# Taking out the idle products: 130 of 144 matrix products whose result nobody reads are removed from a mixed attention, alignment and expert kernel

## The chip, the cores and the metric

The kernel runs on one core of a Trainium2 chip. The time is the device time of one execution in microseconds, and the median of several executions is compared. Five engines work side by side and wait for one another by semaphores: TensorE (PE: matrix products and transposes, with the weight loads as PEld), VectorE (DVE), ScalarE (ACT), GpSimd (POOL) and SyncE (SP, which here issues DMA transfers).

## The reference

Two layers act on x, which is 4 sequences of 512 tokens with 128 features, beside a context of 4 x 77 x 128:

```python
x = x + tanh(g_xattn[0]) * L0_xattn(layernorm(x), ctx)   # 16 heads of 64, attention over 77 context tokens
x = x + tanh(g_ffn[0])   * L0_ffn(layernorm(x))          # 16 experts, 2 chosen per token, and shared experts
x = x + tanh(g_xattn[1]) * L1_xattn(ctx, layernorm(x))   # time warping: distances, cost, backtracking, aligned rows
x = x + tanh(g_ffn[1])   * L1_ffn(layernorm(x))          # 8 experts of 512, 2 chosen per token
```

L1_xattn builds the 77 x 512 matrix of distances between context rows and tokens, accumulates the cheapest path cost through it, walks the path back, and adds to each token the context rows that the path assigns to it. Both expert layers compute logits of the normalised tokens, choose two experts per token, and sum the weighted expert outputs.

## The kernel before

Every engine has one program, written out by hand in order; only semaphores tie them together. All tokens stay in on-chip memory as X (16 tiles of 128 x 128), and TensorE's program goes through the stages in the order of the reference: preparation of the context (to about 50 us), attention (to 137), routing and expert units of layer 0 (to 251), the distance matrix (to 275), the accumulation and the backtracking on VectorE (to 350), the aligned rows (to 364), routing of layer 1 (to 378), its experts (to the end).

The stages meet in normalisations. VectorE computes statistics of X (L741 to L776) and, with ScalarE, the normalised tiles Y (L779, L1361); TensorE then transposes Y (L1783 in layer 0, L1878 before the distances, L1955 in layer 1), ScalarE copies the transposes, and TensorE forms the gate's logits from them (L1639, 16 or 8 columns wide). VectorE's routing starts when all logits of layer 0 are there (L905). Expert products are split in three for precision, 512 columns each (L1717, L1718, L1721).

Around the alignment, TensorE turns the found path positions (L1929) once VectorE has written them (L1172 is the last step); VectorE and ScalarE make four masks (L1196), TensorE multiplies context rows by them (L1938) and transposes the result (L1946), and VectorE adds it to X.

`warm(n, k)` (L1625) puts n products of the identity matrix by itself, 128 x 128, into a bank of the accumulation memory where nothing is kept. It waits for no semaphore and signals none; the instructions behind it in TensorE's program start after it. Its products are 32-bit, and each appears in the trace as two records of L1629. Nine calls stand in TensorE's program: 14 at the start, 30 after the transposes of the attention's result, 4 and 6 around the transposition of layer 0's routing weights, 12 before the distances, 24 and 20 around L1929, 34 before layer 1's transposes.

Of the kernel before, what the change touches and what calls it, by code (L numbers as in the profile page):

```python
# [66 lines left out]
def build(nc, a, out, stage=9):  # L67
    ctx = ExitStack()
    with ctx:
# [222 lines left out]
        def bank(k, n=512, parts=P, lo=0):  # L292
            return PS[0:parts, k, lo:lo + n]
# [110 lines left out]
        def experts(p):  # L404
            return max(p - B, 0)
# [50 lines left out]
        def _(sp):  # L456
# [40 lines left out]
            for p in range(B + E0 // 2, len(UNITS0)):  # L497
                _, b, q = UNITS0[p]
                k = p - B - E0 // 2
                if k >= ROWS_AHEAD:  # L500
                    sp.wait_ge(scaled0, experts(p) - ROWS_AHEAD + 1)
                for h in range(2):
                    sp.dma_start(weight_rows[k % ROWS_AHEAD][F0 * h:F0 * h + F0, :],
                                 comb_rows0[2 * LO * b + 2 * q + h, :].partition_broadcast(F0)
                                 ).then_inc(row_in[k % ROWS_AHEAD], 16)
# [213 lines left out]
        def _(v):  # L719
# [273 lines left out]
            for p in range(B, len(UNITS0)):  # L993
                _, b, q = UNITS0[p]
                weighted_unit(p)
                if p > B + 1 and p + 1 < len(UNITS0):
                    glu_unit(p + 1)
                if b and q == 0:
                    block_done(b - 1)
                glu_low(p)  # L1000
# [333 lines left out]
        def _(s):  # L1334
# [224 lines left out]
            for m, (_, _, w_lo) in enumerate(FC_WORDS):  # L1559
                s.wait_ge(fc_rest, m + 1)  # L1560
                s.activation(w_lo, bank(3 + m % 4), ACT.Copy).then_inc(fc_lo, 1)
# [43 lines left out]
        def _(pe):  # L1605
# [4 lines left out]
            def t_set(k, src, ready, after=None):  # L1610

                for g in range(4):
                    n = 4 * k + g
                    if n > 1:
                        pe.wait_ge(t_evac, n - 1)
                    for w in range(4 * g, 4 * g + 4):
                        ready(w)
                        ins = pe.transpose(bank(g % 2, P, lo=P * (w % 4)), src[:, w, :], ident[:, :])
                    ins.then_inc(t_done, 1)
                    if after and g:  # L1620
                        after(g - 1)
                if after:
                    after(3)

            def warm(n, k=7):  # L1625


                for _ in range(n):
                    pe.matmul(bank(k, P), ident[:, :], ident[:, :], start=True, stop=True)  # L1629
# [14 lines left out]
            def transpose_comb(src, n, into=7):  # L1644
                for q in range(4):
                    ins = pe.transpose(bank(into, P, n, P * q), src[:, n * q:n * q + n], ident[:, :])
                ins.then_inc(combT_done, 1)
# [125 lines left out]
            attention(B - 1, True)  # L1773
            pe.wait_ge(pv_free, 1 + B)
            t_set(T_X1, T2, lambda w: None)
            warm(30)


            logits0 = logits(T_E0, T1, cols[:, NROWS:NROWS + E0], E0)
# [8 lines left out]
            def up_unit0(p):  # L1788
                kind, b, q = UNITS0[p]
                if p >= 3:  # L1790
                    pe.wait_ge(glu0, p - 2)
                x_hi, x_lo = (x[:, 4 * b:4 * b + 4, :].rearrange("p w n -> p (w n)") for x in (x0_hi, x0_lo))
                w1_hi, w1_lo, w3_hi, w3_lo = (
                    (x[:, 2 * q:2 * q + 2, :].rearrange("p e i -> p (e i)") if kind == "expert" else shared[:, :])
                    for x, shared in ((we1_hi, ws1_hi), (we1_lo, ws1_lo), (we3_hi, ws3_hi), (we3_lo, ws3_lo)))
                if kind == "shared":
                    pe.wait_ge(t_hi, b + 1)
                    pe.wait_ge(x0_lo_done, b + 1)
                split_product(bank(3 + p % 3), w3_hi, w3_lo, x_hi, x_lo)
                split_product(bank(p % 3), w1_hi, w1_lo, x_hi, x_lo).then_inc(up0, 1)  # L1800

            def down_unit0(p):
                kind, b, q = UNITS0[p]
                g_hi, g_lo = glu_hi[:, p % 3, :], glu_lo[:, p % 3, :]
                if kind == "shared":
                    if b == 1:
                        pe.wait_ge(route, 2)
                    if b > 1:
                        pe.wait_ge(shared_out, b - 1)
                    pe.wait_ge(glu_lo_done, p + 1)  # L1810
                    split_product(bank(6 + b % 2), ws2_hi[:, :], ws2_lo[:, :], g_hi, g_lo).then_inc(down0, 1)
                    return
                if q == 0:
                    if b:
                        pe.wait_ge(comb_out, b)
                        pe.wait_ge(acc0, b)
                    else:
                        pe.wait_ge(be2_split, 2)
                    routed = combT[:, N * b:N * b + N]
                    pe.matmul(bank(6), be2_lo[:, :], routed, start=True, stop=False)  # L1820
                    pe.matmul(bank(6), be2_hi[:, :], routed, start=False, stop=False)
                pe.wait_ge(glu_lo_done, p + 1)
                split_product(bank(6), we2_hi[:, q, :], we2_lo[:, q, :], g_hi, g_lo, start=False, stop=(q == E0 // 2 - 1)
                              ).then_inc(down0, 1)

            def spread0(p):
                _, b, q = UNITS0[p]
                if p == B:
                    pe.wait_ge(comb_lo, 1)
                else:  # L1830
                    pe.wait_ge(scaled0, experts(p))
                pe.matmul(bank(7), sel0[:, q, :], combT[:, N * b:N * b + N], start=True, stop=True).then_inc(cb0, 1)
# [5 lines left out]
            for p in range(len(UNITS0)):  # L1838
                if p + 2 < len(UNITS0):
                    up_unit0(p + 2)  # L1840
                if p == B:
                    pe.wait_ge(shared_out, B)
                    warm(4, 6)
                    pe.wait_ge(sel_ready, 9)
                    pe.wait_ge(route, R_COMB0)
                    transpose_comb(comb, P)
                    transpose_comb(comb, P, 6)
                    spread0(p)
                    pe.wait_ge(comb_full, 1)
                    warm(6, 6)  # L1850
                if p >= B and experts(p + 1) < E0 // 2:
                    spread0(p + 1)
                down_unit0(p)
# [7 lines left out]
            def context_squares(k):  # L1861
                lo, hi = COST_BANKS[k]
                for b in range(B):
                    pe.matmul(PS[C * b:C * b + C, 2 + k, 0:(hi - lo) * S], ones[:, :],
                              csq[:, b, :].unsqueeze(1).to_broadcast([P, hi - lo, S]), start=True, stop=False)

            for k in range(5):
                context_squares(k)
            warm(12)

            for g in range(4):
                if g < 2:
# [48 lines left out]
                pe.matmul(bank(3 + m % 4), minus_one[:, :], w_hi, start=False, stop=True).then_inc(fc_rest, 1)  # L1921

            pe.wait_ge(back, NR - 7)
            warm(24)
            pe.wait_ge(unskewed, 3)
            by_side = ident[:, :].rearrange("p (b d k) -> p b d k", b=B, d=2)
            for n, (x, d) in enumerate(((rows_up[:, 0:S], 0), (rows_down[:, 0:S], 1),
# [1 line left out]
                ins = pe.matmul(bank(2, B * G16, S, lo=B * G16 * n).rearrange("p (b k) -> p b k", b=B), x,  # L1929
                                by_side[:, :, d, :], start=True, stop=True)  # L1930
            ins.then_inc(vcol_done, 1)
            warm(20)

            for b in range(B):
                pe.wait_ge(mask_done, b + 1)
# [5 lines left out]
            for k in range(4):  # L1941
# [3 lines left out]
                    tokens = aligned.rearrange("p (n w) -> p w n", w=W)[:, w, :]  # L1945
                    ins = pe.transpose(bank(k % 2, P, lo=P * (w % 4)), tokens, ident[:, :])  # L1946
                ins.then_inc(al_turned, 1)
            warm(34)


            logits1 = logits(T_E1, T2, wg1[:, :], E1)
# [95 lines left out]
```

## Time and profile before

| | |
|---|---|
| median of three timed runs | 577.03 us |
| the three runs | 573.18, 577.03, 578.87 us |
| the profiled execution, its time | 570.5 us |
| its span, first to last instruction | 568.8 us |
| what lies around the span | 1.7 us |
| mean granted clock of TensorE | 0.944 of full speed |
| TensorE, VectorE, ScalarE, GpSimd busy | 86%, 75%, 62%, 17% |

A busy share is a mean over the whole span. The stages have different limits, so the table only tells that no engine is idle for long over all; which wait ends last is read stage by stage.

### The profile page before, as it was taken

The numbers are of one execution on the slowest core, as the hardware profiler recorded it, in microseconds if no ns is written. First come the engines' busy times: TensorE is split into PE (matmuls) and PEld (weight loads), VectorE is DVE, ScalarE is ACT, GpSimd is POOL, SyncE is SP. The second block draws the span as 40 slices with busy tenths as digits, with TensorE's granted clock in tenths as the row PEclk, the third lists the DMA queues.
The fourth block names the chain that finished last, engine by engine and source line by source line (L and its number), as shares of the span: only waits on it lengthen the run. The fifth ranks groups of instructions, "written<-read, shape, count | busy, mean of one in ns | idle before, by whom it ended". The sixth has DMA issues, their size and how long they took to land.

```text
span 568.8 us, 8675 instructions
## 1 busy us (share of the span) xinstructions
PE 489.2 (86%) x2723; PEld 381.7 (67%) x2723; DVE 429.0 (75%) x1111; ACT 350.3 (62%) x627; POOL 94.2 (17%) x152
## 2 busy tenths in 40 slices
PE   4987799998988999979928208988999999999996
PEld 4646687876856777745914108776888888888885
DVE  2676997973897988877578987597787767677676
ACT  1667554554564655533467101278899999999994
POOL 8057823405480000000000000040000000000000
PEclk8899999999899999999859757999999999999999
DMA  8500000026002033300000000002200111111002
GB/s 250 113 2 1 0 1 0 0 97 199 1 2 92 22 120 111 109 11 2 28 21 1 1 1 0 1 2 75 83 0 20 37 57 45 48 53 39 1 0 75
DMA packets 18820, 24.48 MB, mean 43 GB/s; under 512 B 6508, under 2 KB 9376, under 8 KB 18528
## 3 DMA queue, kind: packets, MB, share of 16 engines
q1 hardware_dynamic: 17327, 21.09, 12.4%
q10 hardware_dynamic: 1456, 2.95, 1.5%
q8 instruction: 19, 0.31, 0.2%
q14 instruction: 18, 0.14, 0.1%
HBM read 21.93 MB, written 1.44 MB: 41 GB/s over the span
## 4 chain that ended last, share of the span: by engine, by line
PE 63%; DVE 24%; ACT 5%; issue 3%; POOL 2%; DMA 2%; ACTq 2%; DVEq 0%
PE PS L1717 14%; PE PS L1721 13%; PE PS L1718 13%; PE PS L1754 6%; PE PS L1629 5%; PE PS L1743 2%; POOL A_lo L594 2%; DVE R L1160 2%; ACTq L1546 2%; PE PS L1680 2%; DVE glu_lo L889 2%; DVE R L1040 2%; DMA cn<-in_ctx 2%; DVE A L872 1%; ACT A L1474 1%
## 5 line engine op out<-in xcount | busy, mean ns | idle before, releaser
L1214 DVE TENSOR_TENSOR gelu_lo<-R,gelu_hi 128x512 fp32r<-128x512 f32 x128 | 88.6, 693 | 45.3 <-ACT gelu_hi L1584 41.7
L1578 ACT ACTIVATE R<-PS,b1c 128x512 f32<-128x512 f32 x128 | 88.2, 689 | 8.2 <-PE PS L1721 3.1
L1584 ACT ACTIVATE gelu_hi<-R 128x512 fp32r<-128x512 f32 x128 | 81.0, 633 | 4.1
L1629 PE MATMUL PS<-ident 128*128 128x128 f32 x288 | 37.7, 295 | 28.6 <-DVE R L1160 27.1
L1629 PEld LDWEIGHTS PS<-ident 128*128 128x128 f32 x288 | 36.8, 210 | 30.2 <-DVE R L1160 27.7
L1717 PE MATMUL PS<-gelu_hi,fc_lo 128*128 128x512 f32 x128 | 51.5, 402 | 2.8 <-DVE gelu_lo L1214 2.7
L1717 PE MATMUL PS<-x_hi,fc_lo 128*128 128x512 f32 (+1 forms) x128 | 51.0, 398 | 0.1
L1721 PE MATMUL PS<-x_hi,fc_hi 128*128 128x512 f32 (+1 forms) x128 | 50.4, 393 | 0.4 <-DVE T L1231 0.4
L1721 PE MATMUL PS<-gelu_hi,fc_hi 128*128 128x512 f32 x128 | 50.4, 393 | 0.0
L1718 PE MATMUL PS<-gelu_lo,fc_hi 128*128 128x512 f32 x128 | 50.2, 392 | 0.0
L1718 PE MATMUL PS<-x_lo,fc_hi 128*128 128x512 f32 (+1 forms) x128 | 49.9, 390 | 0.0
L1474 ACT ACTIVATE A<-PS,cols 128x512 f32<-128x512 f32 x36 | 24.8, 688 | 29.6 <-PE PS L1721 29.5
L1415 ACT ACTIVATE R<-PS 128x512 f32<-128x512 f32 x32 | 17.4, 595 | 38.4 <-PE PS L1743 38.4
L1754 PE MATMUL PS<-R,Bs 128*128 128x384 f32 (+3 forms) x160 | 36.2, 381 | 1.8 <-ACT R L1418 1.8
L1754 PEld LDWEIGHTS PS<-R,Bs 128*128 128x128 f32 (+1 forms) x160 | 24.3, 191 | 11.8 <-issue 1.2
L872 DVE SCALAR_TENSOR_TENSOR A<-PS,cols,A 128x512 f32<-128x512 f32 x36 | 26.8, 748 | 6.9 <-ACT A L1474 6.2
L1717 PEld LDWEIGHTS PS<-gelu_hi,fc_lo 128*128 128x128 f32 x128 | 24.0, 187 | 9.9 <-DVE gelu_lo L1214 4.8
L1485 ACT ACTIVATE glu_hi<-A 128x512 fp32r<-128x512 f32 x36 | 22.6, 629 | 9.7 <-DVE A L885 8.2
L1721 PEld LDWEIGHTS PS<-x_hi,fc_hi 128*128 128x128 f32 x128 | 23.9, 187 | 6.9 <-DVE T L1231 0.8
L1920 PE MATMUL PS<-R,ident 128*128 128x512 f32 x32 | 18.3, 657 | 11.7 <-ACT fc_hi L1555 10.2
L1721 PEld LDWEIGHTS PS<-gelu_hi,fc_hi 128*128 128x128 f32 x128 | 24.1, 188 | 5.8
L1718 PEld LDWEIGHTS PS<-x_lo,fc_hi 128*128 128x128 f32 x128 | 24.0, 188 | 5.5
(379 smaller groups left out, 1114.5 us busy)
## 6 DMA issues: line engine op xcount, KB each, us to landing
Y<-comb_rows SPq DMA_DIRECT2D x48, 128.0 KB, 2.8
we<-comb_rows SPq DMA_DIRECT2D x18, 256.0 KB, 3.2
R<-in_L_ffn_fc_w SPq DMA_DIRECT2D x1, 2048.0 KB, 9.2
we<-in_L_ffn_We SPq DMA_DIRECT2D x3, 512.0 KB, 7.6
sel_words<-comb_rows SPq DMA_DIRECT2D x6, 256.0 KB, 3.2
X<-in_x ACTq DMA_DIRECT2D x1, 1024.0 KB, 5.7
R<-in_L_xattn_Wkv ACTq DMA_DIRECT2D x1, 1024.0 KB, 8.2
out<-X SPq DMA_DIRECT2D x4, 256.0 KB, 2.6
```

What stands on the lines that cost most here:

```text
L872: v.scalar_tensor_tensor(out=glu[:, p % 3, :], in0=bank(3 + p % 3), scalar=col("be3", q) if kind == "expert" else col("bs3"), in1=silu[:, ...
L1214: v.tensor_tensor(gelu_lo[:, u % 4, :], gelu[:, u % 4, :], gelu_hi[:, u % 4, :].bitcast(F32), ALU.subtract).then_inc(gelu_lo_done, 1)
L1474: s.activation(silu[:, p % 3, :], bank(p % 3), ACT.Silu, bias=col("be1", q) if kind == "expert" else col("bs1")).then_inc(silu0, 1)
L1485: s.activation(glu_hi[:, p % 3, :], glu[:, p % 3, :], ACT.Copy).then_inc(glu_hi_done, 1)
L1578: s.activation(gelu[:, u % 4, :], bank(u % 4), ACT.Gelu_apprx_tanh, bias=b1c[:, u:u + 1]).then_inc(gelu1, 1)
L1584: s.activation(gelu_hi[:, u % 4, :], gelu[:, u % 4, :], ACT.Copy).then_inc(gelu_hi_done, 1)
L1629: pe.matmul(bank(k, P), ident[:, :], ident[:, :], start=True, stop=True)
L1717: pe.matmul(dst, w_lo, x_hi, start=start, stop=False)
L1718: pe.matmul(dst, w_hi, x_lo, start=False, stop=False)
L1721: return pe.matmul(dst, w_hi, x_hi, start=False, stop=stop)
L1754: ins = pe.matmul(bank(6, P * (hi - lo), lo=P * lo), Bs[0:kc, q, :], PT[0:kc, q, P * lo:P * hi], start=(q == 0), stop=(q == len(KC) - 1))
L1920: pe.matmul(bank(3 + m % 4), ident[:, :], w, start=True, stop=False)
```

## The change

All calls of `warm` but the first are removed: 130 of 144 products. The wait for the backtracking (`back`) that stood ahead of the 24 products stays. The programs of the other engines are unchanged, and TensorE's real instructions keep their order.

```diff
             t_set(T_X1, T2, lambda w: None)
-            warm(30)
...
                 if p == B:
                     pe.wait_ge(shared_out, B)
-                    warm(4, 6)
                     pe.wait_ge(sel_ready, 9)
...
                     pe.wait_ge(comb_full, 1)
-                    warm(6, 6)
...
                 context_squares(k)
-            warm(12)
...
             pe.wait_ge(back, NR - 7)
-            warm(24)
             pe.wait_ge(unskewed, 3)
...
             ins.then_inc(vcol_done, 1)
-            warm(20)
...
                 ins.then_inc(al_turned, 1)
-            warm(34)
```

## Rows read from the trace of the kernel before

**Rows 1.** The page: granted clock in 40 slices, and the chain that ended last.

```profile
PEclk8899999999899999999859757999999999999999
...
PE 63%; DVE 24%; ACT 5%; issue 3%; POOL 2%; DMA 2%; ACTq 2%; DVEq 0%
```

**Rows 2.** Stretches: us, length, busy (records) by engine, PEclk, DMA share, GB/s.

```profile
140.00:153.00 13.00, 12.97 (x111) 12.24 (x109) 12.22 (x45) 5.66 (x12) 5.93 (x5) 1.00 0.00 1
153.00:156.40 3.40, 3.40 (x10) 2.72 (x10) 2.40 (x7) 2.10 (x4) 3.28 (x4) 0.50 0.00 0
279.30:285.10 5.80, 5.80 (x28) 5.73 (x28) 3.71 (x26) 0.00 (x0) 0.00 (x0) 0.50 0.20 57
295.30:299.80 4.50, 4.45 (x7) 2.23 (x8) 3.90 (x31) 4.50 (x10) 0.00 (x0) 0.50 0.00 2
317.00:320.20 3.20, 0.00 (x0) 0.00 (x0) 3.20 (x6) 0.60 (x1) 0.00 (x0) 1.00 0.00 0
344.00:347.60 3.60, 3.55 (x17) 3.55 (x17) 3.02 (x29) 0.00 (x0) 0.00 (x0) 0.51 0.00 0
```

**Rows 3.** Timeline, 140 to 155 us: start, length, engine, line, operation [idle before].

```profile
140.09 6.86 PE L1629 MATMUL PS<-ident 128*128 128x128 f32 x60
...
146.41 2.91 DVE L779 TENSOR_SCALAR Y<-X,lnw 128x128 f32<-128x128 f32 x11
...
146.81 2.89 PE L1783 MATMUL PS<-ident,Y 128*128 128x128 f32 x16
...
149.54 3.68 PE L1639 MATMUL PS<-cols,T 128*128 128x16 f32 x32
...
153.35 0.42 DVE L905 TENSOR_REDUCE R<-PS 128x16 f32<-128x256 f32 x1 [0.55 <-PE PS L1639]
...
154.06 0.63 PE L1721 MATMUL PS<-x_hi,ws_hi 128*128 128x512 f32 x1
...
154.48 0.63 PE L1717 MATMUL PS<-x_hi,ws_lo 128*128 128x512 f32 x1
```

**Rows 4.** Timeline, TensorE near 171 to 176 us and 258 to 262 us.

```profile
170.73 1.05 PE L1629 MATMUL PS<-ident 128*128 128x128 f32 x8
...
174.96 1.50 PE L1629 MATMUL PS<-ident 128*128 128x128 f32 x12
...
257.79 2.94 PE L1629 MATMUL PS<-ident 128*128 128x128 f32 x24
...
260.58 1.37 PE L1878 MATMUL PS<-ident,Y 128*128 128x128 f32 x8
```

**Rows 5.** Timeline, 344 to 360 us, TensorE and VectorE.

```profile
344.05 7.28 PE L1629 MATMUL PS<-ident 128*128 128x128 f32 x48 [27.07 <-DVE R L1160]
...
349.73 0.19 DVE L1172 COPY R<-R 128x47 f32<-128x47 f32 x1
...
351.17 0.70 PE L1929 MATMUL PS<-ident,R 128*77 128x64 f32 x8
...
354.06 2.25 DVE L1196 TENSOR_SCALAR R<-R,span 77x512 f32<-77x512 f32 x4 [0.86 <-ACT R L1564]
...
356.23 3.60 PE L1938 MATMUL PS<-R,cn 77*128 77x512 f32 x8
```

**Rows 6.** Timeline, 363 to 375 us, TensorE and VectorE.

```profile
363.29 7.76 PE L1629 MATMUL PS<-ident 128*128 128x128 f32 x68
...
369.92 2.91 DVE L779 TENSOR_SCALAR Y<-X,lnw 128x128 f32<-128x128 f32 x11
...
370.88 2.33 PE L1955 MATMUL PS<-ident,Y 128*128 128x128 f32 x16
...
373.05 1.85 PE L1639 MATMUL PS<-wg,T 128*128 128x8 f32 x16
```

**Rows 7.** Stretches of layer 1's experts, columns as in rows 2.

```profile
378.20:400.00 21.80, 18.55 (x78) 13.47 (x78) 16.16 (x37) 15.49 (x26) 1.26 (x1) 1.00 0.27 76
400.00:550.00 150.00, 150.00 (x650) 121.68 (x650) 110.15 (x165) 141.86 (x216) 0.00 (x0) 1.00 0.10 33
```

## The prediction

> **What bounds the kernel now.** I read the page first: TensorE carries 63% of the chain that ended last, VectorE 24% [rows 1]. That is a mean over unlike stages, so the next view is the row of TensorE's granted clock: it is at full speed nearly everywhere, with a dip in the eleventh slice and another through slices 20 to 25 [rows 1]. Then come the stretches. From about 400 us to the end the layer-1 experts keep TensorE busy without a gap, 650 products in 150 us or 0.23 us each [rows 7]; nothing in that stage changes unless the clock does. The change acts before that, where TensorE waits for VectorE: the two normalisations, the routing, the backtracking and the masks. There the removed products do no work for the output. Their only effects are on the clock, and on the time at which TensorE is free for the next real product.
>
> **What the clock does, by rows.** The column PEclk is 1.00 at 2.4 GHz and 0.50 at 1.2 GHz. It stayed at 2.4 GHz from 140 to 153 us, through the 60 records of the removed thirty products (140.09, 6.86 us) and the transposes [rows 2, 3]. It fell at 153.0, after 3.5 us of products only 16 columns wide (L1639, from 149.54), and came back at 156.4 under 512-column products that had all run slow. In the backtracking TensorE had nothing from 317 on; the clock was 1.00 for the next 3.2 us, and when TensorE next worked, at 344, it was down. When dense work resumed, the low clock lasted a further 3.4 us (153.0 to 156.4), 4.5 us (295.3 to 299.8) and 3.6 us (344.0 to 347.6) [rows 2]. So the clock was lost both in an idle stretch and under thin work, and each loss made the first 3.4 to 4.5 us of the next dense work slow. Thin work that starts slow has no such end: the 5.8 us of single-column products from 279.3 on stayed slow throughout.
>
> What slow costs: a product limited by its weight load takes 3.68/32 = 0.115 us at full clock (L1639) [rows 3] and 5.8/27, about 0.21 us, at 1.2 GHz (28 records in 5.8 us, of which one is shared with its neighbour stretch) [rows 2]. A 512-column product takes 0.42 us slow (154.06 to 154.48) [rows 3] against 0.23 us [rows 7].
>
> **Part A, thirty products before layer 0's transposes.** VectorE's normalisation hides them: its last step, L779, starts at 146.41, TensorE's first transpose of Y at 146.81, the idle products having ended just before [rows 3]. Removing them frees 0.1 us at most and leaves TensorE idle for some 6.6 us (140.1 to 146.8); after the idle stretch that began at 317 the clock was down, though that one was longer (to 344). I take the clock as lost here. So the transposes start slow. No row shows a 128-column transpose at 1.2 GHz. Lower bound: VectorE sets their pace, +0. Upper bound: twice the 2.33 us of sixteen back to back [rows 6], 4.7 us, +1.8. I take 3.8 us, +0.9. The gate's 32 records then run at 0.21 instead of 0.115: +3.0. VectorE idles 0.55 us for exactly these products (L905) [rows 3], and everything of the routing is behind it, so this delay passes through. The shared experts start slow in both versions (153.0 to 156.4 is slow now); in the new one the low stretch may last a few microseconds more, mostly under VectorE's routing: +0.3. Sum **+4.2 us**, between +2 and +7.
>
> **Part B, four and six products around the transposed routing weights.** They start at 170.73 (1.05 us) and 174.96 (1.50 us) [rows 4]. TensorE waits there for VectorE and ScalarE anyway, so as work they cost nothing. Without them, of 6.7 us only some 2 us hold products, in three pieces. Whether that loses the clock no row decides: no stretch at 2.4 GHz in this trace has been as thin without falling. If it falls, the first experts run slow for 3.4 to 6 us and lose half of it, since TensorE is full from there. Bounds 0 and +3; I take **+1.0**.
>
> **Part C, twelve products before the cost matrix.** They fill 257.79 to 260.73; the next work is the transposes at 260.58 [rows 4]. Without them there is an idle gap of 2.8 us, in which an idle TensorE was still granted 2.4 GHz after 317, then transposes with gaps. If the clock falls, the products that build the cost matrix, on the chain, run slow for up to 4 us. Bounds 0 and +3; **+0.9**.
>
> **Part D, twenty-four and twenty products around the aligned rows.** These are partly on the path. VectorE has the rows ready at 349.92 (L1172), yet TensorE is busy with the first group (from 344.05, 48 records over 7.28 us) and the real product L1929 starts at 351.17 [rows 5]: 1.2 us late. Removed, L1929 starts at about 350.0, slow, and takes 1.3 instead of 0.7 us: -0.5 net. The second group also overruns: VectorE's four masks take from 354.06 in steps of 0.56, so the first is ready at 354.6, but L1938 starts at 356.23 and takes 3.60 for eight records, 0.43 us each [rows 5]. Without the group it starts 1.6 us earlier, slow, at 0.86 us a record, or 6.9 us if the clock never came back. By the low stretches above it comes back after 3.4 to 6.8 us of this dense work. The end then lies between 0.0 and 1.7 us after the present one before the 0.5 is taken off: +0.4. The 16 transposes behind it add 0.3. Sum **+0.7**; if the clock came back at once it would be -2.6, at worst +2.5.
>
> **Part E, thirty-four products before layer 1's gate.** VectorE starts Y2 at 369.92, so its first tile is ready at 370.2, while L1955 starts at 370.88 [rows 6]: 0.65 us is gained. But the gap is again about 6.8 us (363.4 to 370.2), so everything is slow: sixteen transposes 3.8 instead of 2.33 us (+1.5, less 0.65), two groups of 16 gate records at +1.5 each (L1639 takes 1.85 us for 16) [rows 6], and between them six 512-column products at +0.19 each, +1.2. That is +5.1 at 378.2. Then the experts run slow for another 4 to 7 us and lose 2 to 3.5, against the 3.2 us that TensorE idles between 378.2 and 400 (18.55 busy of 21.8) [rows 7]. Part of those waits is for VectorE's routing, which is itself late, so the cover is not whole: +0.9. Sum **+6.0**, between +2.5 (clock back during the transposes) and +9.
>
> **The sum.** 4.2 + 1.0 + 0.9 + 0.7 + 6.0 = 12.8 us on the profiled execution of 570.5: 583.3. That execution is faster than all three timed ones, whose median is 577.03, and from which I see no rows; some of them may already hold a longer low stretch at 344 or 153, so I carry 11 of the 12.8 over: **588 us**. With all terms at their lower ends (2 + 0 + 0 - 2.6 + 2.5) it would be 579, at their upper ends (7 + 3 + 3 + 2.5 + 9) 601.
>
> **A rule beside the rows.** The trace has the price of a low start in many places, above. The Trainium skill, "TensorE: Matmul & The Clock Gate", Part 1, says that the penalty of a ramp is below 1% of a typical kernel's span, and that one should not model it closely. By that rule the change would stay within one per cent. The same page, in the section on HAM oscillation, says that the penalty is paid anew after each long gap instead of once, and this kernel's trace agrees that the clock falls more than once, at 153 and again after 320.2. The first of the two is the second rival below.
>
> **Rivals.** *The idle products were the burden.* Where they overrun (1.2 us at 350, 1.6 at 354.6, 0.65 at 370.2), removal frees 3.4 us. If TensorE at half clock stayed hidden under VectorE and ScalarE, the kernel would be faster, about 573.6 us. It decides once all slow stretches together cost less than 3.4 us. Against it: the gate's 32 records alone cost 3.0, and VectorE is shown waiting for them. Chance 0.06; about a third of it would be more than 1% faster. *Few ramps, mostly covered.* The clock comes back within the transposes of L1783 and L1955, and does not fall in the short gaps. Then A is +2 to +3, E is +2.5, B and C nothing, D +0.5: about +6 and 583 us. For it: transposes are steady work and the removed products, of the same width, brought the clock back at 347.6. Against it: sixteen transposes fill less than 4 us, and then gate products follow that lost the clock at 153. Chance 0.22. *Thin stretches fall too.* In B and C the clock falls each time, and the experts at 178 and at 378 each begin with a long low stretch: A 7, B 3, C 2.5, D 2, E 8, less 2.5 as above, about +20, 597 us. Chance 0.17. *The forecast,* two certain losses and half of the doubtful ones, 585 to 592: chance 0.55.
>
> **How the numbers follow.** About 1% is what a measurement of this kernel can tell from no change, so 571.3 to 582.8 counts as the same. The first rival gives 0.02 faster and 0.04 the same; the second, centred on 583, is split, 0.12 the same and 0.10 slower; of the forecast 0.02 is below the bound. Faster 0.02, the same 0.18, slower 0.80. The range runs from the low end, 579, which takes in most of the second rival, to 598, which takes in most of the third; it leaves out the first and the tails.
>
> **What the new profile would show.** The granted clock at 0.50 from about 146 until past 157, and from about 370 until past 380; L1639's 32 records in some 6.8 instead of 3.7 us, with VectorE's idle time before L905 grown to about 4.5 us; L1929 starting within 0.2 us of L1172's end; L1938 some 5 to 6 us long; whether the clock falls near 174 and 261 settles B and C. After 400 us the rate of 0.23 us must be unchanged. The prediction is wrong if the clock holds through the 6.5 us gaps, if it returns inside the transposes, or if VectorE's idle time before L905 stays under 2 us.

## The result and the profile after

The changed kernel takes 585.39 us (median of 4; 581.98 to 589.90) against 575.11 us of the kernel before: ratio 1.022, 95% interval 1.0175 to 1.0267 (the two medians alone stand at 1.018). A ratio goes by the executions within 1.5% of the fastest of their kernel, which leaves out four of the ten of one kernel below (without E) and none of any other. The forecast was 588, and slower. In a later group of runs the same kernel took 583.12 us against 573.49 (1.015, 1.010 to 1.020). So the direction and size hold, but the way there does not match the forecast's sum, as the profile shows. Its own time is 583.63 us, span 581.6, mean granted clock 0.896 instead of 0.944.

The page of the changed kernel, granted clock by slice and the chain, beside [rows 1]:

```profile
PEclk8798899999688999987858855579999999999999
...
PE 61%; DVE 25%; ACT 7%; issue 3%; ACTq 2%; DMA 2%; DVEq 0%
```

There are more slices below 9 than before, and not only where products were removed: the second, fourth and fifth slices lie in code that the change does not touch. Stretches of the changed kernel, columns as in rows 2:

```profile
147.00:150.80 3.80, 0.00 (x0) 0.00 (x0) 3.28 (x21) 0.40 (x2) 0.00 (x0) 0.50 0.01 2
150.90:153.70 2.80, 2.80 (x13) 2.65 (x14) 2.80 (x12) 2.72 (x7) 0.00 (x0) 0.50 0.00 0
153.80:157.20 3.40, 3.40 (x34) 3.40 (x32) 2.67 (x3) 2.57 (x4) 3.32 (x3) 1.00 0.00 0
157.20:164.00 6.80, 6.80 (x20) 5.54 (x20) 4.90 (x17) 2.92 (x5) 5.79 (x16) 0.50 0.00 1
181.20:184.50 3.30, 3.03 (x7) 2.29 (x8) 1.91 (x4) 1.26 (x2) 0.00 (x0) 0.50 0.36 88
...
269.90:276.60 6.70, 6.25 (x36) 2.60 (x40) 3.78 (x18) 2.27 (x9) 0.00 (x0) 0.50 0.01 4
...
331.40:363.70 32.30, 1.27 (x8) 1.12 (x8) 26.09 (x202) 1.34 (x3) 0.00 (x0) 0.50 0.00 1
363.70:371.60 7.90, 7.19 (x8) 2.52 (x8) 1.45 (x3) 3.66 (x7) 0.00 (x0) 0.50 0.00 0
371.60:375.60 4.00, 3.94 (x16) 3.01 (x16) 2.27 (x4) 0.04 (x1) 0.00 (x0) 0.50 0.00 0
...
379.10:385.90 6.80, 3.50 (x16) 3.36 (x17) 6.20 (x30) 3.76 (x9) 0.22 (x1) 0.50 0.00 0
385.90:391.50 5.60, 5.60 (x43) 5.12 (x41) 4.14 (x3) 4.68 (x8) 5.17 (x4) 1.00 0.01 3
415.00:560.00 145.00, 145.00 (x629) 117.72 (x628) 105.56 (x159) 137.05 (x209) 0.00 (x0) 1.00 0.10 30
```

Two things are to be seen. In both long gaps (ending at 150.9 and 382.4) the clock was lost, as forecast, but the transposes alone brought it back, at 153.8 and 385.9. So the gate products of layer 0 ran at full clock until 157.2, when it fell once more, and those of layer 1 throughout. And around the aligned rows it did not come back: eight records of L1938, 7.2 us of nearly gapless work, ran slow from first to last, and so did the transposes after them (L1946), at whose end, 375.6, it was back. The experts at the end are untouched, 629 records in 145 us, 0.23 us each, as in [rows 7].

The changed kernel's timeline, the lines that answer to rows 3, 4, 5 and 6 (TensorE's lines have moved up by the removed ones: L1782 was L1783, L1874 was L1878, L1890 was L1894, L1924 was L1929, L1932 was L1938, L1940 was L1946, L1948 was L1955; the text keeps the old numbers for the last four):

```profile
150.50 2.90 DVE L779 TENSOR_SCALAR Y<-X,lnw 128x128 f32<-128x128 f32 x11
150.90 3.42 PE L1782 MATMUL PS<-ident,Y 128*128 128x128 f32 x16 [6.55 <-DVE Y L779]
154.15 4.06 PE L1639 MATMUL PS<-cols,T 128*128 128x16 f32 x32
158.35 0.42 DVE L905 TENSOR_REDUCE R<-PS 128x16 f32<-128x256 f32 x1 [1.45 <-PE PS L1639]
...
267.56 1.37 PE L1874 MATMUL PS<-ident,Y 128*128 128x128 f32 x8 [2.48 <-DVE Y L779]
...
273.08 6.10 PE L1890 MATMUL PS<-one_row,R 32*32 32x462 f32 x56
...
359.40 0.19 DVE L1172 COPY R<-R 128x47 f32<-128x47 f32 x1
...
359.74 1.27 PE L1924 MATMUL PS<-ident,R 128*77 128x64 f32 x8 [33.04 <-DVE R L1172]
...
363.19 2.25 DVE L1196 TENSOR_SCALAR R<-R,span 77x512 f32<-77x512 f32 x4 [0.86 <-ACT R L1564]
363.72 7.19 PE L1932 MATMUL PS<-R,cn 77*128 77x512 f32 x8 [2.72 <-DVE R L1196]
371.61 3.94 PE L1940 MATMUL PS<-ident,T 128*128 128x128 f32 x16 [0.69 <-ACT T L1567]
...
382.00 2.90 DVE L779 TENSOR_SCALAR Y<-X,lnw 128x128 f32<-128x128 f32 x11
382.40 3.71 PE L1948 MATMUL PS<-ident,Y 128*128 128x128 f32 x16 [6.85 <-DVE Y L779]
385.94 1.85 PE L1639 MATMUL PS<-wg,T 128*128 128x8 f32 x16
```

The gate of layer 0 takes 4.06 us, not the forecast 6.8, and VectorE waits 1.45 us before L905, not 4.5. L1890 (before: L1894), the cost matrix, takes 6.10 us; before it was 4.36.

**Where the profiled difference lies.** The difference between the starts of the same instruction in both traces gives the account. The first product of the attention (L1754) starts at 68.12 us before and 72.23 after: 4.1 us are lost ahead of any edit. From the statistics (L741) to L905: 13.35 instead of 12.45 us, +0.9. Routing, to L1646: +0.4. Experts of layer 0, from L1646 to the next transposed sum (L1618): 79.82 instead of 78.43, +1.4. From there to the accumulation (L1038): 31.80 instead of 28.94, +2.85. Accumulation and backtracking: 0. From L1167 to layer 1's statistics (L741): 18.80 instead of 16.37, +2.4. From there to L1245: 15.29 instead of 14.21, +1.1. Behind it: -0.3. Together +12.9. So 4.1 of these 12.9 us stand ahead of any removed product; below, profiles of other kernels have them or not with the same code there.

### The profile page after: what moved, and what is told of

The parts are those of the page before. It is cut to its first block, busy times and chain, and to the rows that moved or that the text cites. A ratio compares the mean times of both kernels' runs of the same rounds, so it can differ in the third digit from the quotient of the medians.

```text
span 581.6 us, 8157 instructions
## 1 busy us (share of the span) xinstructions
PE 479.7 (82%) x2463; PEld 365.7 (63%) x2463; DVE 430.6 (74%) x1111; ACT 350.3 (60%) x627; POOL 91.4 (16%) x152
## 4 chain that ended last, share of the span: by engine, by line
PE 61%; DVE 25%; ACT 7%; issue 3%; ACTq 2%; DMA 2%; DVEq 0%
PE PS L1717 14%; PE PS L1721 13%; PE PS L1718 13%; PE PS L1754 6%; PE PS L1743 2%; DVE R L1160 2%; PE PS L1680 2%; ACTq L1546 2%; DVE stats L741 2%; DVE R L1040 2%; DVE glu_lo L889 2%; ACT A L1474 1%; DMA cn<-in_ctx 1%; DVE A L872 1%; DVE R L1158 1%
## 5 line engine op out<-in xcount | busy, mean ns | idle before, releaser
L1754 PE MATMUL PS<-R,Bs 128*128 128x384 f32 (+3 forms) x160 | 36.2, 381 | 1.8 <-ACT R L1418 1.8
L1754 PEld LDWEIGHTS PS<-R,Bs 128*128 128x128 f32 (+1 forms) x160 | 24.3, 191 | 11.8 <-issue 1.2
L1717 PEld LDWEIGHTS PS<-gelu_hi,fc_lo 128*128 128x128 f32 x128 | 24.0, 188 | 10.3 <-DVE gelu_lo L1214 5.2
L1924 PE MATMUL PS<-ident,R 128*77 128x64 f32 x8 | 1.3, 339 | 33.0 <-DVE R L1172 33.0
L1717 PEld LDWEIGHTS PS<-x_hi,fc_lo 128*128 128x128 f32 x128 | 24.1, 188 | 5.3
L1718 PEld LDWEIGHTS PS<-gelu_lo,fc_hi 128*128 128x128 f32 x128 | 24.0, 188 | 4.9
```

What stands on the lines that cost most here:

```text
L1717: pe.matmul(dst, w_lo, x_hi, start=start, stop=False)
L1718: pe.matmul(dst, w_hi, x_lo, start=False, stop=False)
L1754: ins = pe.matmul(bank(6, P * (hi - lo), lo=P * lo), Bs[0:kc, q, :], PT[0:kc, q, P * lo:P * hi], start=(q == 0), stop=(q == len(KC) - 1))
```

## The experiments

The first question was whether each group of idle products is worth what the forecast said, the second how much of a single profile is chance. So each group was removed alone from the kernel before (four kernels), and each kept alone (four kernels), and every one was profiled. The groups: A the thirty products, B the three short ones (4, 6 and 12), D the twenty-four and twenty, E the thirty-four. B is therefore the forecast's parts B and C together.

**Without A.**

```diff
-            warm(30)
```

> Only the thirty products ahead of layer 0's transposes are removed. The forecast priced this at +4.2 us (ratio 1.007), the 32 gate records running slow. The trace of the changed kernel speaks for less: the clock came back during the slow transposes, and from the statistics to the start of the routing it took 13.35 us instead of 12.45. By that theory the ratio is 1.002 to 1.003 and that stretch grows by about 1 us; by the forecast it grows by about 4 us. Which of the two it is may also differ from execution to execution.

577.45 us against 574.16; ratio 1.0066 (1.0027 to 1.0105). Timeline of this kernel:

```profile
147.03 3.51 PE L1782 MATMUL PS<-ident,Y 128*128 128x128 f32 x16 [6.56 <-DVE Y L779]
150.38 3.97 PE L1639 MATMUL PS<-cols,T 128*128 128x16 f32 x32
...
154.49 0.42 DVE L905 TENSOR_REDUCE R<-PS 128x16 f32<-128x256 f32 x1 [1.45 <-PE PS L1639]
```

Nearly the same lengths as in the changed kernel: slow transposes, then gate records mostly at full clock. The trace speaks against the forecast's +3.0 for the gate; the time does not settle it, since its interval holds the forecast's 1.007 as well as 1.003.

**Without B.**

```diff
-                    warm(4, 6)
...
-                    warm(6, 6)
...
-            warm(12)
```

> Only the short groups are removed: four and six products around the transposed routing weights, twelve before the distances. Forecast +1.9 us (1.003). In the changed kernel's trace the clock fell at 181 and at 270 and the stretch from the first distance work to the expert biases took 27.1 us instead of 24.2, with another 1.8 us in the experts of layer 0: by that +4 us (1.007). If short gaps keep the clock in most executions, 1.000 to 1.002.

577.86 us; ratio 1.0054 (1.0018 to 1.009). Stretches of this kernel:

```profile
181.20:184.60 3.40, 3.03 (x8) 2.43 (x8) 1.62 (x3) 0.63 (x1) 0.00 (x0) 0.50 0.42 155
...
266.60:273.30 6.70, 6.29 (x40) 3.76 (x44) 5.49 (x23) 4.84 (x16) 1.38 (x5) 0.50 0.01 2
```

The clock falls at 181 and at 266.6, as in the changed kernel. None of the eight profiles of kernels that hold these groups shows a fall in either place; all six without them fall in both. All six, and none of the eight, also fall for 3.4 us at 252 to 257 us, at the end of layer 0's experts. The three groups were only removed together, so what each of them is worth alone is not shown.

**Without D.**

```diff
-            warm(24)
...
-            warm(20)
```

> Only the twenty-four and twenty products around the aligned rows are removed. Forecast +0.7 us (1.001), the overruns of 1.2 and 1.6 us paying for most of the slow products. In the changed kernel's trace this stretch (VectorE's L1167 to the next statistics) took 18.8 us instead of 16.4: +2.4 us (1.004). The rival, that the idle products were the burden here, gives -2.6 us (0.995).

575.96 us; ratio 1.0031 (0.9996 to 1.0066), which by itself is not clear of 1. The stretch L1167 to L741 is 18.60 us. The clock is down from the backtracking to 368.7, through all of L1938:

```profile
324.40:368.70 44.30, 11.51 (x29) 6.15 (x30) 30.09 (x209) 5.04 (x9) 0.00 (x0) 0.50 0.00 0
```

**Without E.**

```diff
-            warm(34)
```

> Only the thirty-four products ahead of layer 1's transposes are removed. Forecast +6.0 us (1.010): transposes, gate records and the first expert products all slow. The changed kernel's trace gives +1.1 us to the start of the routing and nothing behind it, since the clock came back during the transposes: 1.002. If the clock's return depends on when the transposes fall, single executions lie between +1 and +8 us.

576.20 us; ratio 0.9969 (0.9925 to 1.0012), while the medians stand 2 us the other way (576.20 against 574.16): this run is inconclusive. Six of its ten executions lie at 571.2 to 576.8 us and four at 579.8 to 580.7; the ratio goes by the six, the median by all ten. Timeline:

```profile
374.64 3.79 PE L1954 MATMUL PS<-ident,Y 128*128 128x128 f32 x16 [6.87 <-DVE Y L779]
378.22 2.28 PE L1639 MATMUL PS<-wg,T 128*128 128x8 f32 x16
...
383.78 0.28 DVE L1245 TENSOR_REDUCE R<-PS 128x16 f32<-128x128 f32 x1
```

Here the clock returned at 379.1, in the first gate group: 15.30 us from statistics to L1245.

**Only A, only B, only D, only E kept.** Each of these four kernels is the changed one with one group put back.

> Of the removed products only the thirty ahead of layer 0's transposes are put back. If the parts add up, the kernel is slower than the one before by the sum of the others: by the forecast's terms 8.6 us (1.015), by the changed kernel's trace some 7.5 us (1.013). The stretch from statistics to routing should be back at 12.4 us.

> Only the three short groups (4, 6 and 12 products) are put back. By the forecast's terms the rest costs 10.9 us (1.019), by the changed kernel's trace, in which the short groups were the dearest, 4.5 us (1.008).

> Only the two groups around the aligned rows are put back. By the forecast's terms the rest costs 12.1 us (1.021), by the changed kernel's trace 6.3 us (1.011). The stretch from L1167 to the next statistics should be back at 16.4 us.

> Only the thirty-four products ahead of layer 1's transposes are put back. By the forecast's terms the rest costs 6.8 us (1.012), by the changed kernel's trace 8 us (1.014). The stretch from statistics to the start of layer 1's routing should be back at 14.2 us.

Against 570.8 us of the kernel before (7 executions, low for that kernel): 580.20, ratio 1.011 (1.002 to 1.021); 579.98, 1.014 (1.006 to 1.022); 581.41, 1.015 (1.006 to 1.023); 580.73, 1.017 (1.009 to 1.025). The intervals overlap, so they do not rank the groups, and each holds both the forecast's figure and the one expected from the changed kernel's trace. The stage lengths do better. With only D kept, the gap before layer 1's transposes cost nearly the full price that the forecast had named for the way to L1245. The granted clock and the timeline of this kernel:

```profile
370.50:394.30 23.80, 18.42 (x67) 16.53 (x68) 16.64 (x62) 11.07 (x21) 5.37 (x4) 0.50 0.00 0
```

```profile
375.88 3.79 PE L1950 MATMUL PS<-ident,Y 128*128 128x128 f32 x16 [6.85 <-DVE Y L779]
379.47 3.42 PE L1639 MATMUL PS<-wg,T 128*128 128x8 f32 x16
...
385.45 3.42 PE L1639 MATMUL PS<-wg,T 128*128 128x8 f32 x16
```

3.79 us for the transposes (forecast 3.8), 3.42 for each gate group (forecast 3.35), and 19.16 us to L1245 instead of 14.2: +5.0, where the forecast had +5.1. So the forecast's part E is one of two outcomes.

**The two repeats.** The edit without A, and the changed kernel, once more.

> The same edit as in the run without the thirty products, once more. From the statistics to the routing five profiles without them took 13.35 to 13.49 us and five with them 12.41 to 12.45, so the price is 0.95 us in every profile; the times said 3.3 us (1.007). If the times carry a price that the profiles missed, the ratio is again 1.005 or more and this profile may show a longer stretch; if they were chance, 1.002.

> The changed kernel once more, for a second profile. The sum of the parts from stage lengths is 0.95 + 3.0 + 2.0 + 1.9 = about 8 us (1.014); its own times gave 1.022. If the start of the attention falls at 68 us instead of 72 in this execution, its profile should come out about 4 us shorter than the first one, 577 to 578 us of span.

Without A: 575.59 against 573.49, 1.0029 (0.9994 to 1.0065); the stretch to L905 is 13.39 us again. The changed kernel: 583.12, 1.015. Its span is 581.5, not the 577 to 578 expected: the attention did start early (69.20), but now the clock was down in one piece from the backtracking into layer 1's experts, and the way to L1245 took 19.16 us:

```profile
326.00:394.00 68.00, 28.09 (x93) 21.02 (x94) 46.59 (x269) 13.47 (x25) 5.35 (x4) 0.50 0.00 0
```

What one stretch saved, another spent. That expectation fell.

**Stage lengths over all profiles**, in us, each the difference of two starts; the last two columns count profiles.

| stretch | with its group | without it | with | without |
|---|---|---|---|---|
| A: L741 to L905 | 12.41 to 12.45 (12.75, 12.80 in the two trimmed kernels of the last two runs) | 13.35 to 13.49 | 7 | 7 |
| B: L1646 to L1618 | 78.29 to 78.43 | 79.76 to 80.01 | 8 | 6 |
| B: L1618 to L1038 | 28.67 to 29.56 | 30.25 to 31.80 | 8 | 6 |
| D: L1167 to L741 | 16.32 to 17.45 | 18.60 to 18.80 | 6, trimmed ones apart | 6 |
| E: L741 to L1245 | 14.19 to 16.81 | 15.29 to 15.30 (three), 19.16 to 19.17 (three) | 8 | 6 |

The means differ by 0.95 for A (trimmed kernels apart), 1.5 and 1.8 for B, 2.1 for D and 2.2 for E. A least-squares fit of one price per group to all 137 executions of these kernels, the trimmed ones apart (73 of the edited kernels, 64 of the kernel before), gives A 2.5, B 3.3, D 1.7, E 2.0, each with a standard error of 0.5 to 0.6, on a mean of 573.9; the sum is 9.5 us. The fit takes the prices to add up. Without the four long executions of the kernel without E it gives A 2.8, B 3.7, D 2.1, E 0.8 and the same sum, so E's price is the least sure of the four. B and D agree with the stage lengths, E does by the first fit. A does not quite: 1.5 us of its price stand in no stretch around it. In both profiles of the kernel that lacks A alone the clock fell again in layer 1's gate stage (15.76 and 16.12 us to L1245 instead of 14.2), and in one of them the stretch from L1167 took 17.45 us instead of 16.4. That would account for it, but the profile of the kernel that lacks B alone has such a gate too (16.81). Two profiles do not settle this; it stays open.

**Trimmed groups.** The clock that the products keep and the time by which they overrun are two things, so they can be had apart. Here the groups of D and E are shorter, and the first of D starts four steps of the backtracking earlier.

```diff
-            pe.wait_ge(back, NR - 7)
-            warm(24)
+            pe.wait_ge(back, NR - 11)
+            warm(21)
...
-            warm(20)
+            warm(13)
...
-            warm(34)
+            warm(29)
```

> The kernel before, with its late groups cut to the time that TensorE idles anyway: 21 products instead of 24, started four steps of the backtracking (2 us) earlier, 13 instead of 20, 29 instead of 34. If the kept clock is what the products are worth and their overrun is what they cost, it gains 1.2 + 1.5 + 0.6 = about 3 us on the kernel before (ratio 0.994 to 0.996). If the clock is lost more often by the shorter groups, no gain or a loss.

567.73 us against 573.49: ratio 0.990 (0.987 to 0.994), faster than both kernels, and by more than the 0.994 to 0.996 expected. Its timeline:

```profile
341.89 7.33 PE L1629 MATMUL PS<-ident 128*128 128x128 f32 x42 [25.11 <-DVE R L1160]
349.78 0.77 PE L1929 MATMUL PS<-ident,R 128*77 128x64 f32 x8 [0.56 <-DVE R L1172]
350.38 3.12 PE L1629 MATMUL PS<-ident 128*128 128x128 f32 x26
353.34 3.63 PE L1938 MATMUL PS<-R,cn 77*128 77x512 f32 x8
...
360.43 6.64 PE L1629 MATMUL PS<-ident 128*128 128x128 f32 x58
367.45 2.89 PE L1955 MATMUL PS<-ident,Y 128*128 128x128 f32 x16 [0.39 <-DVE Y L779]
```

L1929 now follows L1172's end (349.73) at once, L1938 starts 0.6 us after L1196 began instead of 2.2, and both run at full clock. L1167 to L741 takes 13.71 us instead of 16.37: 2.7 of the 3 us. The 0.6 us ahead of L1955 brought nothing, since the transposes now go at VectorE's pace, 2.89 us instead of 2.33. The median gained 5.8 us, twice what the stretch explains; the other 3 us are not explained. The two profiles differ by 2.9 us. Five of its six executions lie within 0.15 us of each other, at the early end of what is told next.

**Six more products in the preparation.**

```diff
             for h in range(H):
+                if h in (11, 13):
+                    warm(1 if h == 11 else 2)
                 k = item(I_BT + h)
...
+            warm(3)
             have(I_B - 1)
```

> The trimmed kernel with six more idle products in the preparation, in waits near 40 to 44 us. There, in code that the change does not touch, the clock fell at about 44.5 us in the profiles of four of ten kernels or more, and those reached the attention 4 us later. If the added products keep the clock there, the slow half of the executions disappears: a median about 2 us below the trimmed kernel's and a smaller spread. If what differs is fixed before 40 us, no change.

568.00 us, ratio 0.992 (0.989 to 0.995): the same as the trimmed kernel's, so the 2 us expected did not come. Five of six executions of the trimmed kernel were already at the low end, and its profile shows no fall near 44.5, so the run does not tell what the six products do. What they were aimed at is plain in other profiles. The same stretch of unchanged code, in the kernel before and in the changed one:

```profile
44.50:48.00 3.50, 3.50 (x34) 3.50 (x33) 2.90 (x7) 2.25 (x6) 3.50 (x2) 1.00 0.00 0
```

```profile
44.50:48.00 3.50, 3.50 (x18) 3.47 (x19) 1.18 (x3) 1.05 (x2) 3.50 (x2) 0.51 0.00 0
```

34 records against 18. In five of fourteen profiles the clock fell there, and again for 3.4 us at 68.4 to 69.0, just ahead of the attention; their L1754 started at 72.1 to 72.5. The other nine have neither fall, and it started at 67.7 to 69.3. In the changed kernel's first profile the first fall had put TensorE back by 1.3 us at 45.6, so it is a part of the 4 us and not the whole. The kernel before was among the nine, the changed one's first profile among the five.

## Why the prediction was right, and where it was not

The forecast time, sign and size held: 588 against 585.39, +11 against +10.3 us, and in the fit over all executions +9.5. The total hides misses of several steps that cancel, so its closeness is partly luck: by the stage lengths A and E cost 3.2 us where the forecast had 10.2, and B, C and D 5.4 where it had 2.6. That the forecast's 12.8 and the profile's 12.9 agree is chance altogether, since 4.1 of the latter lie ahead of any edit. Of the three signs by which the prediction would be wrong, two came in the profile of the changed kernel: the clock returned inside the transposes (153.8, 385.9), and VectorE's idle time before L905 was 1.45 us, under 2.

**The clock as the mechanism: its loss right, its return not.** Half clock after each of the two gaps, in every profile in which the group was missing (seven and six; in two of the six it had been down since the backtracking), and an unchanged rate of 0.23 us after 400. When it comes back was wrong in A, D and E.

**Part A, +4.2, measured +0.95 in its stretch, 2.5 by the times.** The step that failed is "the gate's 32 records then run at 0.21 instead of 0.115". It took for granted that only dense wide products bring the clock back. Sixteen slow transposes did: in all seven profiles the clock was back by their end or within the gate's first half microsecond, and the gate cost 0.1 to 0.4 us. This is the mechanism of the rival "few ramps, mostly covered", against which I had set the fall at 153. The transposes' own term, +0.9, came out in four of the seven profiles (3.79 instead of 2.89 us); in the three in which the clock came back inside them they took 3.42 to 3.51, +0.5 to +0.6.

**Parts B and C, +1.0 and +0.9, measured +1.5 and +1.8.** The mechanism was right and the chance wrong: I let the clock fall half the time, it fell in six of six, as the rival "thin stretches fall too" had it. The two figures are those of the stretches; the groups were not removed one by one.

**Part D, +0.7, measured +2.1.** The start of L1929 (0.15 us after L1172) and the 0.5 us gained there came out as written. The step that failed is "it comes back after 3.4 to 6.8 us of this dense work": it never came back within L1938 in any of six profiles, 7.2 us against the 5 to 6 forecast. The 6.8 had no row behind it either: no low stretch under dense work in rows 2 is longer than 4.5 us. The transposes behind L1938 took 3.60 to 3.94 us instead of 2.93, up to +1.0 where the forecast had +0.3. L1938's products read 77 rows where those at 153, 295 and 344 read 128; no run varied that, so whether it is the reason stays open. I had taken all gapless work to be alike. Nor did the transposes right behind L1938 always bring the clock back: it was back by 0.1 us after their end in three of the six profiles, and not in the other three.

**Part E, +6.0, measured +2.2 on average, +1.1 or +5.0 in the single profile.** The slow prices were exact (3.79, 3.42) where they applied. What failed is that they always apply: in three of the six profiles without the group the clock came back in the transposes or early in the gate. The 0.65 us counted as gained by the earlier start was not one, as the trimmed kernel shows. And behind L1245 there was hardly a loss, where I had +0.9: to the second L1646 it took 9.4 to 9.7 us in twelve of fourteen profiles (10.1 and 10.9 in two), and from there to the last transposes 172.0 us in all.

**The reference point.** I took 2 us off because the longer executions of the kernel before might already hold lost clock. Lost clock there was, but in a place that I had not looked at: up to 4 us by the start of the attention. Two slips in the bounds changed nothing: the third rival takes off 2.5 us "as above" where the sum takes off 1.8, and Part D's -2.6 does not follow from its terms, which give -2.8 if the clock is never lost and -2.1 if only L1929 is slow.

**The rule of the Trainium skill,** "TensorE: Matmul & The Clock Gate", Part 1, that a ramp costs under 1% of a typical span, held for each of the four groups singly (0.3 to 0.6% by the fit) and not for this kernel's sum, 1.7%. The Trainium skill, same page, section on HAM oscillation, says that the penalty is paid again after each long wait and not once; the profiles without A, D and E agree, with a slow stretch behind each long gap.

**The rival "the idle products were the burden"** named a true cost, 2.7 us by the trimmed kernel, that lies beside the gain and not against it.

## What to carry to other kernels

Idle products before a waiting stage are worth the clock that they keep, here about 9.5 us of 574 for all, of which the three smallest groups together made about 3.3; they cost by the time that they run past the moment at which their wait ends. Size them from the trace so that they end just before it: here the trimmed kernel was 1% faster, half of which its profile explains. And look at where the clock changes in several profiles before pricing one.

## What the runs showed of the hardware

- The clock fell under uninterrupted work too: in all fourteen profiles under the 16-column products of layer 0's gate or within 0.2 us of their end (153.0 in the kernel before), and under the one-column products near 280 us (279.3). In three of the eight profiles that hold group E it fell 0.1 to 1.2 us behind the first 8-column group of layer 1's gate (376.9, 378.8, 382.6).
- In the changed kernel it rose at the end of 4 us of slow transposes (371.6 to 375.6) and not during the 7.2 us of L1938 before them. In the repeat (326.0 to 394.0) the same transposes did not bring it back.
- The falls and rises come at other places of the same program from one execution to the next. The kernel before spread over 569.9 to 578.9 us in 64 executions, 41 of them above 573. Profiles with the fall near 44.5 us reach the attention 3 to 5 us later than those without it. That the trimmed kernels spread so little (11 of 12 executions of the second within 2.1 us) no run explains.
- At half clock, the sixteen 128-column transposes of layer 1 take 3.79 us and at full clock 2.33: a factor of 1.6 and not 2.
